# Attention and graph attention in one program: GpSimd's deviations computed one block ahead, two adjacency loads issued before the stores, the first mask cells interleaved with the last head features, and one load and one set of edge copies moved in their queues

### What is the reference?

```python
h = relu(layernorm(x))
x = x + L0(h, key, value, adj)      # attention
h = relu(layernorm(x))
x = x + L1(h, adj)                  # graph attention, 8 heads of 64, then an MLP

def L0(query, key, value, adj):
    q, k, v = query @ Wq.T + bq, key @ Wk.T + bk, value @ Wv.T + bv
    s = (q @ k.T) / 4096 ** 0.5 * adj
    s = where(abs(s) < 1e-5, -1e9, s)
    return softmax(s) @ v @ Wm.T + bm

def L1(x, adj):
    Wh = einsum("nf,hfd->hnd", x, W)
    e = leaky_relu((Wh @ a1)[:, :, None] + (Wh @ a2)[:, None, :], 0.2)
    att = softmax(where(adj > 0, e, -9e15))
    h = elu(att @ Wh)               # heads side by side: 4096 x 512
    for W, b in three layers: h = relu(h @ W.T + b)
    return h @ W4.T + b4
```

### What was edited?

In attention, SyncE issues the two adjacency tiles of block 0 before the last two stores of h and without their wait, and GpSimd's first copy of edges to 8 bits comes behind the maximum of block 0 instead of ahead of it. The deviations of the first 28 tiles, and the two memsets that they need, move on GpSimd from after the last block's edge copies to before the rows of block 14 are moved; a partition maximum into a scratch row follows them. GpSimd also adds EPS itself. Tiles 28 and 29 get their deviation after four of its additions in the last outputs, tiles 30 and 31 at the end, as before. TensorE makes feature product 1 directly behind 0, and VectorE copies two exponents before it finishes the last rows. Two cells of the first head of graph attention are made by ScalarE and VectorE between the last feature splits, and TensorE waits per chunk for the parts that the chunk reads. The load of the first encoded block for the MLP moves in SyncE's queue to the start of the last block of the last group.

```diff
...
         def _(sp):
-            def load_adj(b, k, par):
-
-                sp.wait_ge(score_free, (b * JP + k) + RING - 1)
+            def load_adj(b, k, par, wait=True):
+                if wait:
+                    sp.wait_ge(score_free, (b * JP + k) + RING - 1)
                 sp.dma_start(adj[:, par], adj_v[k, :, :, bass.ds(b * QB, QB)]).then_inc(adj_in[par], 16)
...
-            def load_block(b):
-                with sp.Fori(0, JP // 2) as kk:
+            def load_block(b, first=0):
+                with sp.Fori(first, JP // 2) as kk:
                     for par in range(2):
...
             sp.dma_start(h_t[0][:].rearrange("p a t i -> p (a t i)"), ht_dram[0]).then_inc(h_in[0], 16)
+            for par in range(2):
+                load_adj(0, par, par, False)
             made["last_stores"]()
...
             sp.dma_start(h_t[1][:].rearrange("p a t i -> p (a t i)"), ht_dram[1]).then_inc(h_in[1], 16)
-            load_block(0)
+            load_block(0, 1)
             sp.wait_ge(*made["weights_stored"])
...
+        filled, spread_done, rstd_done = sem("filled_hf"), sem("spread_hf"), sem("rstd2_hf")
+        heads_in.update({"filled": filled, "spread_done": spread_done, "rstd_done": rstd_done})
+        made["row_sums_done"] = sums_done
+
         @block.gpsimd
         def _(pool):
+            power, spread, scale, d_top = (heads_in[n] for n in ("power", "spread", "scale2", "d_top"))
+
+            def deviation(step, b0, b1):
+                tiles = slice(2 * b0, 2 * b1)
+                pool.wait_ge(filled, 2)
+                pool.wait_ge(sums_done, 3 * b1)
+                nc.gpsimd.tensor_scalar(spread[:, tiles], row_sums[:, tiles, 1], EPS, None, ALU.add).then_inc(spread_done, 1)
+                pool.wait_ge(spread_done, step)
+                nc.gpsimd.tensor_tensor(scale[:, tiles], spread[:, tiles], power[:, tiles], ALU.pow).then_inc(rstd_done, 1)
+
+            def early_deviations(b1):
+                nc.gpsimd.memset(power[:], -0.5).then_inc(filled, 1)
+                nc.gpsimd.memset(heads_in["share"][:], 1.0 / NODES).then_inc(filled, 1)
+                deviation(1, 0, b1)
+                nc.gpsimd.partition_all_reduce(d_top[:, 1], power[:, 0:HEADS], P, RMAX).then_inc(filled, 1)
+
+            made["deviations"], made["deviation"] = early_deviations, deviation
+
             def top_of(b):
...
+            top_of(0)
             narrow_edges(0)
-            top_of(0)
             for b in range(1, BLOCKS - 1):
...
                 top_of(b)
+            made["deviations"](BLOCKS - 2)
             move_rows(BLOCKS - 2)
...
         def _(pool):
-            nc.gpsimd.memset(power[:], -0.5).then_inc(filled, 1)
-            nc.gpsimd.memset(share[:], 1.0 / NODES).then_inc(filled, 1)
-
-            def reciprocal_spread(k, tiles):
-                pool.wait_ge(filled, 2)
-                pool.wait_ge(spread_done, k)
-                nc.gpsimd.tensor_tensor(scale[:, tiles], spread[:, tiles], power[:, tiles], ALU.pow).then_inc(rstd_done, 1)
-
-            reciprocal_spread(1, slice(0, EARLY))
             before["last_top"]()
...
             for q in range(EARLY):
+                if q == 4:
+                    before["deviation"](2, STAGES2 - 2, STAGES2 - 1)
                 add(q)
-            reciprocal_spread(2, slice(EARLY, TILES))
+            before["deviation"](3, STAGES2 - 1, STAGES2)
             for q in range(EARLY, TILES):
                 add(q)
+            pool.wait_ge(filled, 3)
             pool.wait_ge(factor_step, 1)
...
             features(0)
+            features(1)
             for q in range(EARLY, TILES):
...
             mean_columns()
-            for u in range(1, 6):
+            for u in range(2, 6):
                 features(u)
...
             def relu(q):
+                act.wait_ge(shift_done, 1 if q < EARLY - 2 else 2 if q < EARLY else 3)
                 if q < EARLY:
-                    act.wait_ge(shift_done, 1)
                     act.wait_ge(*tile_in(q))
                 else:
-                    act.wait_ge(shift_done, 2)
                     act.wait_ge(turned, q - 1)
...
             nc.scalar.copy(fac_parts1[:, :, :, 1], fac_rest[:]).then_inc(fac_cast, 1)
-            for u in range(3, 2 * PAIRS):
-                leading(u)
-                trailing(u - 1)
-                if u == 6:
-                    act.wait_ge(mean_done, 1)
-                    nc.scalar.activation(node["mean"][:], psum[:, 4, :], ACT.Copy, scale=1.0 / UP).then_inc(mean_copied, 1)
-            trailing(2 * PAIRS - 1)
+            def split(u0, u1, after=None):
+                for u in range(u0, u1):
+                    leading(u)
+                    trailing(u - 1)
+                    if u == 6:
+                        act.wait_ge(mean_done, 1)
+                        nc.scalar.activation(node["mean"][:], psum[:, 4, :], ACT.Copy, scale=1.0 / UP).then_inc(mean_copied, 1)
+                    if after:
+                        after(u)
+                if u1 == 2 * PAIRS:
+                    trailing(u1 - 1)
+
+            split(3, 24)
+            made["last_splits"] = lambda after: split(24, 2 * PAIRS, after)
...
                         copy_exponents(q)
-
-            early, late = slice(0, EARLY), slice(EARLY, TILES)
-            before["last_masks"](lambda: spread_of(early, before["first_rows"]), lambda: shift_of(1, early))
+                if k == 6:
+                    shift_of(2, slice(EARLY - 2, EARLY))
+
+            before["last_masks"](lambda: shift_of(1, slice(0, EARLY - 2)))
             before["last_probabilities"](tiles_of)
-            before["last_rows"](last_rows, tile_in(TILES - 1))
-            spread_of(late, before["all_rows"])
             for q in range(EARLY - 2, EARLY):
                 copy_exponents(q)
-            shift_of(2, late)
+            before["last_rows"](last_rows, tile_in(TILES - 1))
+            shift_of(3, slice(EARLY, TILES))
             for q in range(EARLY, TILES):
...
             nc.vector.tensor_tensor(fac_parts1[:, :, :, 2], fac_rest[:], fac_parts1[:, :, :, 1], ALU.subtract).then_inc(fac_left, 1)
-            for u in range(4, 2 * PAIRS):
-                product(u)
-                middle(u - 1)
-            middle(2 * PAIRS - 1)
+            def split(u0, u1, after=None):
+                for u in range(u0, u1):
+                    product(u)
+                    middle(u - 1)
+                    if after:
+                        after(u)
+                if u1 == 2 * PAIRS:
+                    middle(u1 - 1)
+
+            split(4, 28)
+            made["last_products"] = lambda after: split(28, 2 * PAIRS, after)
...
                 "parts": tuple((s, 2 * PAIRS) for s in (x1_high, x1_mid, x1_low, x2_high, x2_low)),
-                "columns": (columns_done, 2 + 2 * STAGES), "rows": ((rows_stored, 16 * GROUPS),),
+                "columns": (columns_done, 2 + 2 * STAGES), "group_columns": (columns_done, 14), "rows": ((rows_stored, 16 * GROUPS),),
                 "stages": tuple((s, 32 * STAGES // 2) for s in stage_stored),
...
                 last = BLOCKS - 1
+                if gr == GROUPS - 1:
+                    sp.wait_ge(enc_stored, (gr * BLOCKS + 1) * SUBS * 16)
+                    sp.dma_start(enc0, enc_v[0]).then_inc(mlp_in["enc"], 16)
                 for h in range(GROUP - 2):
...
                     next_parts(GROUP - 1)
-                else:
-
-                    sp.wait_ge(enc_stored, (gr * BLOCKS + 1) * SUBS * 16)
-                    sp.dma_start(enc0, enc_v[0]).then_inc(mlp_in["enc"], 16)
...
+            def first_gates(u):
+                if u in EARLY_GATES:
+                    act.wait_ge(s_in[0], 16)
+                    act.wait_ge(made["feature_done"], 12)
+                    gates(0, 0, 0, EARLY_GATES.index(u), EARLY_GATES.index(u) + 1)
+
+            EARLY_GATES = (25, 29)
             act.sem_inc(below_done, RING)
             act.wait_ge(*made["gates"])
+            made["last_splits"](first_gates)
             act.wait_ge(*made["features"])
+            gates(0, 0, 0, len(EARLY_GATES), CHUNKS)
+            heads(0, 0, GROUP, 1)
             for gr in range(GROUPS):
...
                     constants.weights_high(act, mlp_views(words)[0], mlp_in)
-                with act.Fori(0, BLOCKS - 1 if gr == GROUPS - 1 else BLOCKS) as b:
+                with act.Fori(0 if gr else 1, BLOCKS - 1 if gr == GROUPS - 1 else BLOCKS) as b:
                     heads(gr, b, GROUP)
...
                 wait_alone(dve, s_in[h % 2], ((gr * BLOCKS + b) * (GROUP // 2) + h // 2) * 16 + 16, sems.dve)
-                for c in range(CHUNKS + 1):
+                for c in range(*(chunks or (0, CHUNKS + 1))):
                     n = head_number(gr, b, h) * CHUNKS + c
...
                             dve.wait_ge(stored, value)
-                    head(gr, b, h, (gr, b, h - 1) if h else before)
-
-            FIRST, START = CHUNKS // 2, 0
```

(38 more changed lines are left out.)

### What did one profiled run look like?

How to read it: one execution, slowest core, us unless ns; L and a number is a source line. 1 busy time by engine, 2 the same in 40 slices (tenths; PEclk the granted TensorE clock), 3 DMA queues, 4 the chain that set the end, 5 groups by cost and what they waited for, 6 DMA issues and landing times. The chain is left out here.

```text
span 3094.1 us, 86604 instructions
## 1 busy us (share of the span) xinstructions
PE 2997.2 (97%) x28894; PEld 2370.7 (77%) x28902; DVE 2461.6 (80%) x4419; ACT 2072.0 (67%) x3270; POOL 261.9 (8%) x323
## 2 busy tenths in 40 slices
PE   8998999999999999999968899999999999999998
PEld 4557666666666666666646799999999999999854
DVE  4665888888888888888868888888888888888775
ACT  2553554454544444454445799999999999999765
POOL 0220000000000000000043520000000000000000
PEclk9999999999999999999989999999999999999999
DMA  5444133333333333223342511111124111112144
GB/s 189 170 164 104 59 78 80 75 78 81 82 88 88 88 88 81 75 78 78 79 107 71 170 50 52 52 56 50 53 84 153 50 53 57 50 57 61 48 157 150
DMA packets 206957, 269.24 MB, mean 87 GB/s; under 512 B 13169, under 2 KB 153969, under 8 KB 204401
## 3 DMA queue, kind: packets, MB, share of 16 engines
q1 hardware_dynamic: 197296, 224.93, 22.7%
q0 software_dynamic: 9408, 40.90, 7.7%
HBM read 270.71 MB, written 62.19 MB: 108 GB/s over the span
## 5 line engine op out<-in xcount | busy, mean ns | idle before, releaser
L1714 PE MATMUL psum<-x_parts,h_room 128*128 128x195 bf16 (+1 forms) x16384 | 1168.7, 235 | 20.1 <-DVE h_room L1602 20.1
L1714 PEld LDWEIGHTS psum<-x_parts,h_room 128*128 128x128 fp8e4 x16384 | 1167.2, 98 | 21.5 <-issue 19.8
L1556 ACT ACTIVATE h_room<-s_row,gate_d 128x512 int8<-128x512 f32 x1792 | 1099.6, 709 | 46.2 <-DMA s_row<-srow_dram 24.4
L1596 DVE TENSOR_TENSOR h_room<-h_room 128x512 int32<-128x512 int32 x512 | 355.2, 694 | 85.2 <-issue 26.4
L575 PE MATMUL psum<-v,prob 128*128 (+1 forms) x1024 | 389.8, 381 | 16.1 <-DVE prob L712 15.4
L799 ACT ACTIVATE weight<-strip 128x512 f32 x256 | 161.3, 630 | 347.3 <-DVE strip L648 342.7
L577 PE MATMUL psum<-v,prob 128*128 (+1 forms) x1024 | 389.9, 381 | 0.0
L576 PE MATMUL psum<-v,prob 128*128 (+1 forms) x1024 | 389.8, 381 | 0.0
L1602 DVE TENSOR_TENSOR h_room<-h_room 128x512 int32<-128x512 int32 x512 | 350.8, 685 | 0.0
L557 PE MATMUL psum<-h_t,g 128*128 128x256 f16 x3072 | 340.1, 274 | 9.2 <-DVE strip L648 6.8
L557 PE MATMUL psum<-h_t_odd,g 128*128 128x256 f16 x3072 | 337.9, 273 | 0.0
(11 more groups left out here) (194 smaller groups left out, 2805.9 us busy)
## 6 DMA issues: line engine op xcount, KB each, us to landing
adj<-adjT SPq DMA_DIRECT2D x256, 256.0 KB, 2.7
h_room<-edge_dram SPq DMA_DIRECT2D x64, 512.0 KB, 4.1
edge_dram<-adjT POOLq DMA_DIRECT2D x32, 512.0 KB, 11.7
s_row<-srow_dram SPq DMA_DIRECT2D x64, 256.0 KB, 3.3
key_t<-keyT SPq DMA_DIRECT2D x8, 1024.0 KB, 6.1
x_tile<-x SPq DMA_DIRECT2D x32, 256.0 KB, 2.7
value_t<-valueT SPq DMA_DIRECT2D x8, 1024.0 KB, 5.8
ht_dram<-h_stage SPq DMA_DIRECT2D x16, 512.0 KB, 2.9
```

The lines of the kernel that those rows point to most:

```text
L1556: ins = nc.scalar.activation(gate[:, c % RING, a], s_row[:, h % 2], ACT.Sign, scale=1.0, bias=node["gate_d"][:, t:t + 1, gr * GROUP + h])
L1596: nc.vector.tensor_tensor(words_of(lower[:, slot]), words_of(gate[:, slot]), words_of(edges[:, t:t + CHUNK, :]), ALU.bitwise_and).then_inc ...
L1714: return nc.tensor.matmul(psum[:, h % 2 * SUBS + s, cols], stationary, x[:, h, tile].rearrange("p q c -> p (q c)"), start=start, stop=stop ...
```

### What were the times without the change?

| what | before |
| --- | --- |
| median of three runs | 3094.6 us (3093.34 to 3096.45) |
| the profiled execution's own time | 3095.83 us |
| its span in the profile | 3094.1 us |
| PE (TensorE) busy | 2997.2 us, 97% |
| DVE (VectorE) busy | 2461.6 us, 80% |
| ACT (ScalarE) busy | 2072.0 us, 67% |
| POOL (GpSimd) busy | 261.9 us, 8% |
| mean granted TensorE clock | 0.985 of full speed |

### What happened to the run time?

Faster: a run takes 0.92% less time than it did.

The changed kernel takes 3065.9 us, median of four runs (3065.52 to 3071.05), against 3095.52 us for the kernel before (3093.34 to 3097.63), whose median takes in a fourth run beside the three of the table above. The ratio is 0.9908 with a 95% interval of 0.9891 to 0.9925. The time is 29.6 us less, and inside the forecast range.

The account below looks back on a forecast made before the run. TensorE was taken to bound the kernel, with the change acting at seams where it idles: 3094.6 - 17 - 7 - 3 - 5 - 5 + 2 = 3059.6 us. Predicted was 3059 us, with 3050 to 3074 holding it 8 times in 10.

Parts of the forecast that it names:

- Main cause: Attention's last block: with the power taken a block earlier, the last reduction starts some 17 us sooner and TensorE's waits shrink, -17 us.
- The reason given for GpSimd's idle stretches: Attention's last block: GpSimd's idle 11.81 and 5.99 us were read as changing from one kind of operation to the other.
- its strongest way to fail: GpSimd still changes code before the last reduction, power among additions stalls loads, interleaved cells hold up features: about 3101 us.
- Attention's start (-7 us): First adjacency tiles no longer queue behind stores or share DMA engines with edge copies; TensorE's 6.8 us wait goes.
- MLP's start (-5 us): VectorE no longer waits 4.48 us for the encoded block, which ScalarE's gates and so TensorE inherit.
- Features' start (-3 us): Exponents copied before the last rows finish remove a 4.82 us wait; VectorE paces the stage, so 3 us counted.
- Graph attention's start (-5 us): TensorE's first chunk starts earlier against an 11.7 us wait; ScalarE's gates remain the pace, VectorE's splits delayed a little.
- The cost (+2 us): Power for tiles 28 and 29 among GpSimd's additions: a 6 to 12 us change of operation may stall loads a little.

### Why was the prediction right, and which of its terms were not?

The time was to fall by 35 us, to 3059, and fell by 29.6 us, to 3065.9. The main cause was named correctly: GpSimd's maximum of attention's last block now starts 17 us sooner, and about half of the whole gain is from there. Two of the five gains forecast, 8 us together, were next to nothing. In what follows the seam is TensorE's stretch from the end of attention's last scores to its first output product.

**Main cause: the last block's maximum no longer queues behind the power (-17 us forecast).** Before, GpSimd still had the power for 30 tiles to do when the minima were there, and the maximum started 17.4 us behind the minima, where it now starts 0.5 us behind. The seam was 27.2 us and is 10.3 us. TensorE's wait for the first normalised tiles fell from 18.3 to 4.5 us, and the one behind it from 7.0 to 3.8 us. In the trace of before (us in total, times, longest) that second one is the longest in

```profile
PE psum L575 <- DVE prob L712: 15.4, 9, 7.0
```

With the deviations put back at their old place, and the scratch maximum behind them left out, the kernel took 3080.96 us, the seam was 27.7 us, and the third head of graph attention came 14.7 us later, counted from the end of the scores. That is about half of the whole gain (12.7 us of 29.6 when each kernel is set against the kernel before that ran beside it).

The reason given for GpSimd's idle stretches also held. A MODIFY_POOL_CONFIG instruction stands in its queue wherever it goes from elementwise work to the partition maximum or back, and the next instruction starts 5.4 to 12.3 us later where nothing else holds it. The scratch maximum, whose result nobody reads, brings the switch back to the maximum at a place where nobody waits. Without it the last maximum started 11.0 us behind the minima, the seam was 20.7 us and the kernel took 3075.52 us: 10.4 of the 17.4 us at the seam are the scratch maximum's, and 7.0 the moved power's. The Trainium skill, GPSIMD Engine Reference, section 2.1, says that the first call to freshly loaded GpSimd code costs about 6 us with no visible instruction. The traces agree for the way to the maximum where the DMA engines are quiet (5.4 to 6.1 us), have 6.9 to 7.3 us for the way back there, and show 10.2 to 12.3 us beside edge copies. What the prediction named as its strongest way to fail, a change of code brought back by the copies of edges issued in between, did not happen: no such instruction stands ahead of the last maximum in the changed kernel. Its 3101 us for that case also isn't reached by the costs it names: without the 17 us gained, and with 12 and 5 us more, its sum gives 3093.6.

**Attention's start (-7 us): right, 7.6 us.** The two causes named weren't equal. With the edge copies back ahead of the maximum of block 0 and only the early loads kept, 6.8 of the 7.6 us stayed. VectorE began on the first adjacency tile 16.4 us behind the first scores before, and 4.5 us now.

**MLP's start (-5 us): right, 4.6 us.** In the stretch from the 61st to the last head (65.7 us, now 61.1) VectorE no longer waits 4.48 us for the first encoded block: its load is there, and it starts right behind its own work. All seven kernels with the moved load have 61.1 us. Only the traces show this term; it wasn't tried alone.

**Features' start (-3 us): wrong, nothing.** The step that failed was that VectorE's start hangs on when TensorE turns the last two tiles. TensorE did turn them about 3 us sooner. But the factors by which VectorE multiplies the features need a maximum from GpSimd (d_top in the lines), and GpSimd turns to it only after its two last additions and then prepares for it. Counted from VectorE's copy of the sums, with which it begins to finish attention's last rows, its last step on what GpSimd reduces begins 3.1 us sooner, at 10.1 us instead of 13.2, but GpSimd's additions end at 9.1 us before and 9.3 after, and the maximum starts at 15.0 and 14.9. So VectorE only waits longer, 4.53 us instead of 1.51. Before and after:

```profile
1676.92 0.39 POOL L1045 PARTITION_ALL_REDUCE d_top<-d_top  x1 [5.87 <-issue]
1677.35 0.59 DVE L1310 TENSOR_TENSOR words<-adj,d_top 128x256 f32<-128x256 f32 x1 [1.51 <-POOL d_top L1045]
```

```profile
1648.11 2.68 POOL L1050 TENSOR_TENSOR adj<-adj,h_t 128x512 f32<-128x512 f32 x2 [1.12 <-ACT h_t L1185]
...
1656.43 0.39 POOL L1061 PARTITION_ALL_REDUCE d_top<-d_top  x1 [5.64 <-issue]
1656.85 0.59 DVE L1330 TENSOR_TENSOR words<-adj,d_top 128x256 f32<-128x256 f32 x1 [4.53 <-POOL d_top L1061]
```

VectorE's first product stands at 19.9 us before and 19.8 us after. With the old order of features and exponents the kernel took 3068.39 us, the first product stood at 20.5 us, and the third head was no later. The same kind of preparation that gave the main gain holds this stage, and the prediction did not look for it there. No run took it away here.

**Graph attention's start (-5 us): wrong, about 1 at most.** The step that failed was to count TensorE's earlier first chunk as gained, though the same sentence said that ScalarE's gates remain the pace. The first chunk does start 5 us sooner. But the gates did remain the pace: ScalarE's last gate of the third head ends 155.9 us behind the copy of the sums, and 157.3 with all cells made behind the splits, 1.4 us later and not 5. And of the two early cells only the first is whole when TensorE starts: the upper part of the second is made behind the third cell's lower part, which needs ScalarE's gates. So the second chunk waits 1.83 us, another wait of 2.33 us follows in the second head (0.7 to 1.4 us in the five other kernels with early cells), and TensorE's granted clock is at its lower level (0.50, which is 1.2 of 2.4 GHz) for the first chunk, as it was before, and dips again behind the later wait:

```profile
1748.00:1752.00 4.00, 4.00 (x31) 3.78 (x31) 3.16 (x4) 3.42 (x6) 2.85 (x2) 0.50 0.02 4
...
1780.00:1784.00 4.00, 2.14 (x23) 2.11 (x24) 3.89 (x8) 4.00 (x8) 1.25 (x1) 0.86 0.00 0
1784.00:1788.00 4.00, 4.00 (x44) 3.91 (x42) 3.83 (x8) 4.00 (x7) 0.00 (x0) 0.71 0.18 66
```

(Stretch, length, busy us of PE, PEld, DVE, ACT and POOL with instructions, clock, DMA share, GB/s.) With all cells made after the splits the kernel took 3067.51 us; the third head came 169.2 us behind the copy of the sums, and 168.1 to 169.6 in six kernels with the early cells.

**The cost (+2 us): the size was near by luck, the reason wrong.** The outputs of the last block take 1.7 us more. It was put down to a change of code before the power of tiles 28 and 29. There is none, since additions and power need no switch between them, and with that power in place but the first deviations put back the outputs took 74.4 us (74.5 before). What the outputs lose goes with the earlier start itself: ScalarE waits 3.02 us for the second pair of x tiles, whose loads run beside the last edge copies and land 12.2 and 12.9 us behind their issue (2.8 and 3.1 us where the copies were issued later), and VectorE then waits 3.71 us for ScalarE. Before, these loads landed while everything waited for the maximum. That these loads alone make the 1.7 us was not shown: with the last edge copies issued behind the maximum, and no scratch maximum, the outputs were longer still (77.4 us), with those copies and a switch of 12.0 us beside them.

### What carries over to other kernels?

When a shared engine does two kinds of work, look for what stands between the last input of the critical operation and its start, and at idle time put down to issue in particular: put the switch of code where nobody waits, if need be with an operation whose result is thrown away. A wait removed from the engine with the highest share is a gain only if the next stage's first instruction moves; follow that instruction's own releaser first. Starting the bottleneck engine early is worth only what its feeders can sustain behind the first pieces, and here that was about 1 us at most for a start 5 us earlier.

### What did the runs show of the hardware that was not expected?

GpSimd's switch between elementwise code and the partition maximum has no fixed price. From the MODIFY_POOL_CONFIG to the next instruction it was 5.7 us (kernel before), 5.8 us (edge copies moved away) and 10.2 us (edge copies beside it) for the way to the maximum. For the way to elementwise work, in the kernel before, it was 11.8 us with edge copies under way and 6.9 us when they were done. Issuing the copies behind the maximum instead of ahead of it moved the long switch with them, from the maximum to the additions (11.99 us idle). In the eight traces together the way to the maximum took 5.4 to 6.1 us in all 23 cases with the DMA engines' share at 0.02 or less, and the way to elementwise work 6.9 to 7.3 us in 3 such cases; beside edge copies the two took 10.2 us (once) and 10.6 to 12.3 us (13 times). Whether they act over the DMA engines or through GpSimd, which issues them, no run shows. Additions and the power need no switch between them, and memsets and DMA issues bring none either. And the switch was behind the wait for the minima, not ahead of it: in the kernel without the scratch maximum it starts at 1558.9 us, after the minima's last step at 1558.18, although GpSimd had been idle since 1552.4.
